# Routing done inside the attention pipeline instead of ahead of the experts

### Which function is being tuned?

```python
x = x + _L0_attn_ref(_layernorm(x, axis=-1), ...)              # gated delta rule
x = x + _L0_xattn_ref(_layernorm(x, axis=-1), ctx_2048, ...)   # banded attention
x = x + _L0_ffn_ref(_layernorm(x, axis=-1), ...)               # mixture of experts
...
# inside _L0_ffn_ref: NUM_EXPERTS 128, NUM_KEPT 48, TOP_K 8, HIDDEN 256, INTER 96, CAP 96
x = hidden_states.reshape(-1, H)                     # 4096 tokens
logits = x @ gate_weight.T
logits = jnp.where(old_to_new[None, :] == -1, -jnp.inf, logits)
probs = jax.nn.softmax(logits.astype(jnp.float32), axis=-1).astype(logits.dtype)
top_v, top_i = jax.lax.top_k(probs, TOP_K)
top_v = top_v / jnp.sum(top_v, axis=-1, keepdims=True)
sel_new = old_to_new[top_i]
...
pos = jnp.sum(jnp.cumsum(oh, axis=0) * oh, axis=-1) - 1   # place in the expert's list
valid = pos < CAP                                          # the first 96 tokens only
...
gu = jnp.einsum('ech,eoh->eco', xb, gate_up_proj)
g, u = jnp.split(gu, 2, axis=-1)
h = jax.nn.silu(g) * u
out = jnp.einsum('eci,ehi->ech', h, down_proj)
...
final = jnp.zeros_like(x).at[tok].add(y * w[:, None])
```

### What was edited?

The routing of a tile leaves the experts stage and becomes part of the attention's slots. Statistics are taken in the second unit of the tile one later, normalisation, transposition, logits and choice in the slots of the tile two later, and the mark in `queue`, the weights and the write of the row three later. All routing buffers are single, except the rows `hw` (two); the transposed tile, the logits and the transposed choice use bank `m0`, which the projection of q and k uses as well. The attention takes its tiles in the order 0, 16, 1, 17, ..., so that the halves of the tokens take turns. Constants for the routing (the 1 MB `ramp` among them), the memset of `queue` and the gate's transposition go to the attention's start; after its last tile a chain finishes the routing of the last tiles. `queue` and the rows in HBM are now made in `build` and handed to both stages. The unrolled part at the start of the attention is eight slots, not four.

```diff
-def banded_attention(nc, X, dram, sems):
+def banded_attention(nc, X, dram, sems, queue, rows):
...
+        hw = [sb(f"r_hw{p}", [P, ROW]) for p in range(2)]
+        hT = sb("r_hT", [P, 2, P])
+        lg = sb("r_lg", [P, NEW])
+        top = sb("r_top", [P, TOPK])
+        low = sb("r_low", [P, NEW])
+        chosen = sb("r_chosen", [P, NEW], BF16)
...
-            for k in range(4):
-                slot(0, k)
-            with slot.engine.Fori(1, UNITS // 4 - 1) as t:
+            for k in range(8):
+                slot(k // 4, k % 4)
+            with slot.engine.Fori(2, UNITS // 4 - 1) as t:
                 for k in range(4):
...
+        def place(t, p, ahead):
+
+            return t + (p + ahead) // 2, (p + ahead) % 2
+
+        def at(t, p, ahead):
+
+            m, half = place(t, p, ahead)
+            return m + half * (TILES // 2)
...
+            for dst, src in ((names, "c_names"), (ramp, "c_ramp"), (gate, "w_gate"), (o2n, "old_to_new")):
+                sp.dma_start(dst[:, :], dram[src]).then_inc(loaded, 16)
...
+            def send_rows(e, half, where):
+                sp.wait_ge(w_s, e + 1)
+                dst = rows_t[where] if isinstance(where, int) else \
+                    rows_t[bass.ds(where, 1)].rearrange("n p d -> (n p) d")
+                sp.sem_inc(held, 1)
+                sp.dma_start(dst, hw[half][:, :]).then_inc(rows_out[half], 16)
...
+                if b == 1 and has_past(t, k, 3):
+                    send_rows(i - 3, 1 - p, at(t, p, -3))
...
+                after(pe, queue_s, i - 4)
+                after(pe, lg_s, i - 4)
...
+            def turn(e, half):
+                pe.wait_ge(h_s, e + 1)
+                after(pe, queue_s, e)
+                for c in range(2):
+                    m = nc.tensor.transpose(m0[:, c * P:(c + 1) * P], hw[half][:, c * P:(c + 1) * P], ident32[:, :])
+                m.then_inc(hT_mm, 1)
+
+            def route(e):
+                pe.wait_ge(hT_s, e + 1)
+                for c in range(2):
+                    m = nc.tensor.matmul(m0[:, 2 * P:2 * P + NEW], hT[:, c, :], gT[:, c, :],
+                                         start=(c == 0), stop=(c == 1))
+                m.then_inc(l_mm, 1)
+
+            def turn_chosen(e, half):
+                pe.wait_ge(chosen_s, e + 1)
+                nc.tensor.matmul(m0[64 * half:64 * half + NEW, 0:P], chosen[:, :], identb[:, :],
+                                 start=True, stop=True).then_inc(c_mm, 1)
...
+                    if n == 2 and b == 0 and has_past(t, k, 3):
+                        turn_chosen(i - 3, 1 - p)
+                    if n == 2 and b == 1 and has_past(t, k, 2):
+                        pe.wait_ge(r0_s, 2 * (i + 3) if has_tile(t, k, 2) else 2 * TILES)
+                        turn(i - 2, p)
+                    if n == 5 and b == 1 and has_past(t, k, 2):
+                        route(i - 2)
...
+            turn_chosen(TILES - 3, 1)
             out_project(TILES - 1)
+            turn(TILES - 2, 0)
             combine(TILES - 1)
+            route(TILES - 2)
+            turn_chosen(TILES - 2, 0)
+            turn(TILES - 1, 1)
+            route(TILES - 1)
+            turn_chosen(TILES - 1, 1)
...
+            def route_norm(e):
+                act.wait_ge(rstats, 2 * (e + 1))
+                nc.scalar.activation(rlv[:, :], rmv[:, 1:2], ACT.Ln, bias=eps[:, :]).then_inc(rrs_s, 1)
+                act.wait_ge(rrs_s, 2 * e + 1)
+                after(act, h_s, e)
+                nc.scalar.activation(rrs[:, :], rlv[:, :], ACT.Exp, scale=-0.5).then_inc(rrs_s, 1)
+
+            def take_turned(e):
+                act.wait_ge(hT_mm, e + 1)
+                after(act, l_mm, e)
+                nc.scalar.copy(hT[:, :, :].rearrange("p c t -> p (c t)"), m0[:, 0:2 * P]).then_inc(hT_s, 1)
+
+            def choice_exps(e):
+                act.wait_ge(ntop_s, e + 1)
+                after(act, em_s, e)
+                nc.scalar.activation(ex[:, :], lg[:, :], ACT.Exp, bias=ntop[:, :]).then_inc(ex_s, 1)
...
+                    if n == 0 and b == 0 and has_past(t, k, 2):
+                        route_norm(i - 2)
+                    if n == 3 and b == 0 and has_past(t, k, 3):
+                        choice_exps(i - 3)
+                    if n == 3 and b == 1 and has_past(t, k, 2):
+                        take_turned(i - 2)
...
+            nc.vector.memset(queue[:, :], 0.0).then_inc(queue_0, 1)
+            dve.wait_ge(loaded, 16 * 17)
+            nc.vector.tensor_copy(o2nf[:, :], o2n[:, :]).then_inc(o2n_s, 1)
+            dve.wait_ge(o2n_s, 1)
+            nc.vector.tensor_scalar(perm[:, :], names[:, :], o2nf[:, 0:1], None, ALU.is_equal).then_inc(perm_s, 1)
...
+            def route_stats(e, where):
+                dve.wait_ge(x_s, e + 1)
+                after(dve, rstats, 2 * e)
+                dve.sem_inc(held, 1)
+                nc.vector.bn_stats(rst[:, :], tile_of(where)).then_inc(rstats, 1)
...
+            def route_normalise(e, half, before, where):
+                dve.wait_ge(rrs_s, 2 * (e + 1))
+                after(dve, rows_out[half], 16 * before)
+                nc.vector.tensor_scalar(hw[half][:, 0:HID], tile_of(where), rmv[:, 0:1], rrs[:, 0:1],
+                                        ALU.subtract, ALU.mult).then_inc(h_s, 1)
+
+            def logits(e):
+                dve.wait_ge(l_mm, e + 1)
+                after(dve, ex_s, e)
+                nc.vector.tensor_copy(lg[:, :], m0[:, 2 * P:2 * P + NEW]).then_inc(lg_s, 1)
...
+            def choose(e):
+                dve.wait_ge(lg_s, e + 1)
+                dve.sem_inc(held, 1)
+                nc.vector.max(top[:, :], lg[:, :]).then_inc(top_s, 1)
+
+            def lower(e):
+                dve.wait_ge(top_s, e + 1)
+                nc.vector.tensor_scalar(ntop[:, :], top[:, 0:1], -1.0, None, ALU.mult).then_inc(ntop_s, 1)
+                nc.vector.match_replace(out=low[:, :], in_to_replace=top[:, :], in_values=lg[:, :],
+                                        imm_value=-3e38).then_inc(low_s, 1)
...
+            def mark(e):
+                dve.wait_ge(low_s, e + 1)
+                after(dve, c_mm, e)
+                nc.vector.tensor_tensor(chosen[:, :], low[:, :], lg[:, :], ALU.not_equal).then_inc(chosen_s, 1)
...
+            def enqueue(e, half, m):
+                dve.wait_ge(c_mm, e + 1)
+                if isinstance(e, int) and e == 0:
+                    dve.wait_ge(queue_0, 1)
+                r = 64 * half
+                where = bass.ds(m * P, P)
+                nc.vector.tensor_tensor(queue[r:r + NEW, where], m0[r:r + NEW, 0:P], ramp[r:r + NEW, where],
+                                        ALU.mult).then_inc(queue_s, 1)
+
+            def mask(e):
+                dve.wait_ge(ex_s, e + 1)
+                dve.wait_ge(chosen_s, e + 1)
+                nc.vector.scalar_tensor_tensor(out=em[:, :], in0=ex[:, :], scalar=1.0, in1=chosen[:, :],
+                                               op0=ALU.mult, op1=ALU.mult, accum_out=es[:, :]).then_inc(em_s, 1)
+
+            def invert(e):
+                dve.wait_ge(em_s, e + 1)
+                nc.vector.reciprocal(ei[:, :], es[:, :]).then_inc(ei_s, 1)
+
+            def weigh_rows(e, half):
+                dve.wait_ge(ei_s, e + 1)
+                nc.vector.tensor_scalar(hw[half][:, HID:ROW], em[:, :], ei[:, 0:1], None, ALU.mult
...
+                        if n == 4 and b == 0 and has_past(t, k, 3):
+                            enqueue(i - 3, 1 - p, place(t, p, -3)[0])
+                if b == 1 and has_past(t, k, 1):
+                    add(i - 1, at(t, p, -1))
+                if b == 0 and has_past(t, k, 2):
+                    route_normalise(i - 2, p, t - 1, at(t, p, -2))
+                if has_next_unit(t, k):
+                    maximum(u + 1, 6)
                 if b == 0 and has_tile(t, k, 1):
                     take_v(i + 1, 1 - p)
                 if has_next_unit(t, k):
-                    for n in range(6, SUB):
-                        maximum(u + 1, n)
+                    maximum(u + 1, 7)
+                if b == 0 and has_past(t, k, 3):
+                    mask(i - 3)
+                if b == 1 and has_past(t, k, 1):
+                    route_stats(i - 1, at(t, p, -1))
                 if not first:
                     divide(u - 1, 1 - b, i - 1 if b == 0 else i)
+                if b == 0 and has_past(t, k, 3):
+                    invert(i - 3)
+                if b == 1 and has_past(t, k, 2):
+                    logits(i - 2)
                 if b == 0 and has_tile(t, k, 2):
                     take_qk(i + 2)
+                if b == 0 and has_past(t, k, 3):
+                    weigh_rows(i - 3, 1 - p)
+                if b == 1 and has_past(t, k, 2):
+                    choose(i - 2)
+                if b == 1 and has_past(t, k, 1):
+                    route_spread(i - 1)
+                if b == 1 and has_past(t, k, 2):
+                    lower(i - 2)
+                    mark(i - 2)
```

(168 more changed lines are left out.)

192 lines of the change are left out of this document (23 added, 169 removed).

### Where does the old version spend its time?

The page is one execution under the profiler, slowest core; times in us unless marked ns, Lnnn a source line. Parts: engine busy times, 40 slices in busy tenths (PEclk is TensorE's granted clock), DMA queues, the critical chain, the costliest instruction groups (busy, mean ns, idle before and its releaser), DMA issues. The chain is left out here.

```text
span 1830.0 us, 49355 instructions
## 1 busy us (share of the span) xinstructions
PE 1446.4 (79%) x17813; PEld 973.8 (53%) x17813; DVE 1172.3 (64%) x2846; ACT 855.2 (47%) x1881; POOL 423.0 (23%) x582
## 2 busy tenths in 40 slices
PE   3899999999999973788888888888888836404763
PEld 2677777777777772444444444444444424204543
DVE  4877877887878643566666666666666548893332
ACT  4666666556666530455555555555555523201110
POOL 1311221211221202222222222222222100005775
PEclk9999999999999995999999999999999955557786
DMA  4000000000000001222222222222222151105673
GB/s 144 2 3 3 3 2 3 3 3 3 3 3 2 3 3 55 74 77 76 76 76 76 76 76 76 76 76 76 76 76 76 43 188 55 41 0 133 149 162 55
DMA packets 81455, 100.34 MB, mean 55 GB/s; under 512 B 14619, under 2 KB 74784, under 8 KB 76576
## 3 DMA queue, kind: packets, MB, share of 16 engines
q1 hardware_dynamic: 73632, 88.36, 16.1%
q0 software_dynamic: 7680, 9.98, 3.2%
HBM read 71.25 MB, written 26.61 MB: 53 GB/s over the span
## 5 line engine op out<-in xcount | busy, mean ns | idle before, releaser
L1266 ACT ACTIVATE b_PT<-b_bS 128x384 f32<-128x384 f32 x512 | 246.4, 489 | 315.6 <-PE b_bS L1170 307.9
L1368 DVE TENSOR_REDUCE b_nm<-b_bM 128x2 f32<-128x384 f32 x512 | 260.4, 548 | 31.5 <-PE b_bM L1147 22.4
L1142 PE MATMUL b_bM<-b_band,b_identb 128*128 128x384 bf16 x512 | 174.3, 340 | 66.4 <-DVE b_nm L1368 41.9
L1165 PE MATMUL b_bS<-b_band,b_identb 128*128 128x384 bf16 x512 | 170.0, 332 | 22.3 <-DMA b_QS<-b_MT 18.6
L1147 PE MATMUL b_bM<-b_KS,b_QS 72*128 72x192 bf16 x1024 | 171.6, 249 | 0.0
L1170 PE MATMUL b_bS<-b_QS,b_KS 128*128 128x192 bf16 x1024 | 168.1, 246 | 0.0
L644 DVE SCALAR_TENSOR_TENSOR a_y<-a_zp,a_cw,a_y 128x256 f32<-128x256 f32 x336 | 143.0, 484 | 33.3 <-ACT a_zp L445 32.1
L1377 DVE LOAD_MASK_SELECT b_den<-b_bO x64 | 0.9, 14 | 226.4 <-PE b_bO L1183 226.4
L1183 PE MATMUL b_bO<-b_PT,b_VA 128*32 128x192 f32 x2048 | 136.4, 338 | 4.2 <-ACT b_PT L1266 0.5
L1142 PEld LDWEIGHTS b_bM<-b_band,b_identb 128*128 128x128 bf16 x512 | 49.4, 97 | 160.0 <-DVE b_nm L1368 110.6
L313 PE MATMUL a_L<-a_Ti,a_AL 64*64 64x64 f32 x3072 | 110.0, 223 | 28.1 <-DVE a_o L747 19.6
(11 more groups left out here) (208 smaller groups left out, 3066.3 us busy)
## 6 DMA issues: line engine op xcount, KB each, us to landing
b_KS<-b_scratch SPq DMA_DIRECT2D x96, 192.0 KB
b_QS<-b_scratch SPq DMA_DIRECT2D x96, 192.0 KB
b_scratch<-b_parts SPq DMA_DIRECT2D x64, 192.0 KB, 2.3
e_wgu<-in_w_gu SPq DMA_DIRECT2D x48, 192.0 KB, 3.1
e_rows<-e_hw SPq DMA_DIRECT2D x32, 152.0 KB, 1.8
e_wdn<-in_w_dn SPq DMA_DIRECT2D x48, 96.0 KB, 3.6
b_ctx<-in_ctx SPq DMA_DIRECT2D x32, 128.0 KB, 2.0
out_dram<-x_residual SPq DMA_DIRECT2D x2, 2048.0 KB
```

The costliest lines, as they stand in the source:

```text
L1142: nc.tensor.matmul(o[:, 0:2 * SPAN].rearrange("p (h k) -> p h k", h=2), identb[:, :], band[:, qt:qt + 1, :].to_broadcast([P, 2, SPAN]), st ...
L1165: nc.tensor.matmul(o[:, 0:2 * SPAN].rearrange("p (h k) -> p h k", h=2), identb[:, :], band[:, kt:kt + 1, :].to_broadcast([P, 2, SPAN]), st ...
L1266: nc.scalar.activation(PT[n % 4][:, :, :].rearrange("p h t -> p (h t)"), bS[n % 2][:, 0:2 * SPAN], ACT.Exp).then_inc(exp_s, 1)
L1368: nc.vector.tensor_reduce(nm[:, qt, 2 * hp:2 * hp + 2], bM[n % 2][:, 0:2 * SPAN].rearrange("p (h k) -> p h k", h=2), AX.X, ALU.max, negate ...
```

### How fast was the old version?

| | |
|---|---|
| time, median of 3 runs | 1831.22 us (1831.13 to 1832.14) |
| the profiled execution's own time | 1831.81 us |
| its span | 1830.0 us |
| busy PE / DVE / ACT / POOL | 1446.4 / 1172.3 / 855.2 / 423.0 us |
| share of the span PE / DVE / ACT / POOL | 79% / 64% / 47% / 23% |
| HBM read, written | 71.25 MB, 26.61 MB |

### Did it help?

Faster: a run takes 3.8% less time than it did.

The kernel after the change took 1762.6 us (median of 4 runs, 1761.53 to 1763.72), against 1831.18 us before (4 runs). The ratio is 0.9623, with a 95% interval of 0.9607 to 0.9638: 68.6 us less. The profiled executions have spans of 1830.0 and 1760.6 us.

The account below looks back on a forecast made before the run. PE was taken to bound the attention's middle, busy 534 of 600 us. The terms -108 + 32 + 14 + 9 + 6 = -47 us gave 1784 us, with a range of 1755 to 1820 us.

Parts of the forecast that it names:

- The exposed stretch: Between the attention's last `add` and the first picking round: of 114 us, 108 go and about 6 stay.
- the bare chain of the last tiles: At the attention's end: routing of the last two tiles runs unhidden, with the last write adding about 9 us.
- The attention's start: Loading the 1 MB `ramp` and the memset hold up the start of the attention, adding 6 us.
- Work that stands at the end of DVE's slots: In the attention: most new DVE work, of 2.5 us a tile, hides in 7.0 us idle a tile for weighted sums.
- The operations among the row maxima and between the exponentials: In the attention's tiles: normalisation, mark and new ACT operations add 0.4 us a tile, 14 us in all.
- PE's matmuls: In the attention: PE's routing work, 63 us at half clock, adds about 32 us at the full clock.
- The strongest rival: Attention's chain from maxima to scores: inserted waits paid fully, tile grows 3.5 us, not 1.4; 67 us more, 1851 us; slower: 0.08.

Follow-up runs that it names:

- the control: The changed kernel with the chosen tokens' marks sent to a spare tile and the queue preset by a load; 1759.45 us, ratio 0.9617 to the kernel before.

### Why the gain was forecast in the right direction and a third too small

The main cause of the gain is that the routing was a stretch of its own in which only routing ran, and that it now runs beside the attention. Between the last `add` of the attention and the first picking round lay 114.1 us; after the change it is 13.2 us. That gives 100.9 us, and the attention gives back 31: 5.0 at its start, 24.0 over its 32 tiles and 1.8 at its end. With 1.2 us more in the untouched first stage and 0.4 less in the expert loop the sum is the measured 69.4 us between the two spans.

The forecast, a gain of 47 us, went by the same steps, and each can be checked against the traces and against runs of the changed kernel with parts of the routing work left out. In those runs the marks of the chosen tokens went to a spare tile and the queue was preset, so that the rest could go on; with nothing left out, that kernel took 724.7 us between its first and last normalised tile (31 tiles), where the kernel before took 704.4 us.

- The exposed stretch was to lose 108 us and the bare chain of the last tiles was to cost 9, 99 us together. Measured are 100.9 less and 1.8 more at the end of the attention: 99.1 us. Right. The last tile's chain is about 7 us from its `add` to its weights, and with the 1.8 us that is the 9 us.
- The attention's start was to pay 6 us for the loads and the memset. Measured are 5.0 us. Right in size. The last load of the projections' weights was issued 2.3 us later, counted from the end of the first stage, behind four more loads, and took 3.8 us to land instead of 1.9, with the 1 MB constant in flight. The memset cost nothing: DVE waited another 2.35 us for that load after it.
- Work that stands at the end of DVE's slots was to be hidden in its wait for the weighted sums. Right: with all of it left out, 1.6 us of busy time a tile, the 31 tiles took 724.1 us instead of 724.7.
- The operations among the row maxima and between the exponentials were to cost 14 us. The mechanism was the one forecast: in-order lists, in which PE waits for the next maximum and for ACT's copy of the transposed tile. A single size for it does not exist. With the matmuls there, leaving out the two on DVE gave 11.4 us, the four on ACT 9.6 us, and all DVE and ACT work 19.9 us; without the matmuls, all DVE and ACT work cost only 712.8 - 704.4 = 8.4 us.
- PE's matmuls were to cost their own time, 63 us at half clock read as 32 us at the full clock, because PE is busy 89% of the attention. This is the step that failed. With the matmuls kept and all routing of DVE and ACT in the slots left out, the 31 tiles took 704.8 us, and before the change they took 704.4 us: alone, the matmuls cost 0.4 us (4.4 us over the whole attention, from its first normalised tile to its last shuffle, 767.3 against 762.9 us, of which 4.0 in its last part). Even with the DVE and ACT work there they cost 11.9 us in the 31 tiles, and 14.4 us over the whole attention, less than half of the 32. Before the change PE had 65.6 us of idle time in 600: 36.6 us of waits for the maxima, 14.8 us for a DMA ahead of the scores, 8.1 us for POOL's split of the maxima. With the matmuls alone the waits for the maxima fell to 26.8 us and those for the split to 0.2 us; PE's busy time rose by 13.5 us in those 600 and its idle time fell by as much. The three groups of routing matmuls are themselves busy 30.9 us there (14.8, 9.9 and 6.2), so more than half of that lay within time in which other matmuls were counted as busy. The halving of the 63 us was not the fault: for 32 tiles the groups' 30.9 us in 26 tiles come to 38 us. What failed is the step of adding that time to the tile's.

So the two terms that together were 46 us (32 and 14) measured 24.0 us. The 22 us between them are nearly the whole miss; the time still fell into the range because that reached 29 us below the point.

The 24.0 us are no sum of independent costs, which is what the forecast took them for. Over the 31 tiles, the matmuls alone added 0.4 us and the DVE and ACT work alone 8.4 us, but both together 20.3 us (704.4 to 724.7): 11.5 us come only when both are there. A reading that fits is that the matmuls are free where PE would wait anyway, and cost once the insertions of DVE and ACT have made PE late; no run tests it further.

The Trainium skill, in "TensorE: Matmul & The Clock Gate" (the table at the page's head), has VectorE, ScalarE and GpSimd queues as strictly first in, first out. The trace agrees: ACT's copy for the gate product stands behind exponentials, and the product's weight load waits 11.1 us for it in 25 tiles. The same skill, in "Perfetto Trace Analysis" (section "Optimization Strategies"), advises, where the matmul engine is idle waiting for other engines, to optimise the engines that block it. These runs agree: without the DVE and ACT work 19.9 of the 20.3 us were gone, with all matmuls kept; leaving out the matmuls had given 11.9 us.

The strongest rival, that every inserted wait is paid in full and a tile grows by 3.5 us, did not come: a tile grew by 24.0/32 = 0.75 us. The chain from the maxima to the scores did not take up all the insertions, since the 1.6 us at the end of the slots fell into DVE's wait for the weighted sums, 184.7 us for 26.4 tiles, or 7.0 us a tile.

The 1.2 us in the first stage, whose code is unchanged, are no effect of the change that these runs could show: its last addition starts at 690.4 us in the control and at 688.9 to 691.6 us in the five kernels with parts left out. The order of the tiles by halves and the writes of the rows were not tried apart, but they stand in the kernel with the matmuls alone as well, so that the three together cost 0.4 us in 31 tiles.

### What carries over to other kernels?

A serial stage of small operations that needs only finished tiles can be laid into the pipeline that makes them; here 101 us of exposed time cost 31 us elsewhere. When costing such a move, a busy share of 89% on the bounding engine does not mean that added work costs its duration: look at which waits make up the other 11%, and whether the new work can be placed just ahead of them. What is expensive is an operation on a less busy engine that stands between two operations the bounding engine waits for: here 0.69 us of them cost 0.37 us a tile. Put it where that less busy engine itself waits for long, as the operations at the end of the slots were. And such costs need not add up: two additions that cost 0.4 and 8.4 us alone cost 20.3 us together.

### What did the runs show of the hardware that was not expected?

The records of matmuls overlap, so that the durations of small ones overstate what they add. In the kernel with the routing matmuls alone, between 800 and 1400 us, the 182 records of the routing matmuls have durations of 265, 272 and 237 ns, 47.9 us in all. Their groups, with the overlap inside a group counted once, are busy 30.9 us, 1.2 us a tile. PE's busy time in those 600 us rose by only 13.5 us (534.4 to 548.0), 0.5 us a tile, as each group also overlaps its neighbours: the two transpositions below are recorded as 0.38 us, and the next matmul starts after 0.22 us.

```profile
1010.67 0.38 PE L1290 MATMUL b_m<-b_ident,r_hw 128*128 128x128 f32 x2
1010.89 0.33 PE L1227 MATMUL b_bM<-b_band,b_identb 128*128 128x384 bf16 x1
```

At half clock (granted 0.50, the 1.2 GHz level) the gate products averaged 422 ns and the transpositions 448 ns; in the attention, at granted 1.00 (2.4 GHz), they averaged 265 to 284 and 272 ns. The duration of one record thus changed by a factor of 1.5 to 1.6. What the group is busy changed by more: 34.8 us in 32 tiles against 14.8 us in 26 for the gate products, and 22.0 against 9.9 us for the transpositions, a factor of 1.9 and 1.8 a tile. The lines at half clock, from the kernel before:

```profile
L1729 PE MATMUL e_bL<-e_gT,e_hT 128*128 128x48 f32 x128 | 34.8, 422 | 30.7 <-ACT e_hT L1825 30.7
L1722 PE MATMUL e_bT<-e_ident,e_hw 128*128 128x128 f32 x64 | 22.0, 448 | 9.1 <-DVE e_hw L1899 9.1
```

The Trainium skill, in "TensorE: Matmul & The Clock Gate" (section "What's actually happening"), has the clock set by how busy PE has been lately. This fits the rows: PE busy 63.5 of 114.7 us in the old routing stretch at 0.50, and 537 of 600 us in the attention at 1.00. How much of the routing's 114 us was due to the lower clock was not measured.
